# The first layer of narrow chunks: one float32 product or three float32r products of two-part operands

## What was changed

Narrow chunks copy the two float32r parts of the first-layer weights as wide ones do (on ScalarE for one expert, on VectorE for the other), make a float32r part of their transposed tokens on ScalarE and the remainder on VectorE, and run three float32r matmuls of 128 columns per half of an expert's hidden features, where one float32 matmul of 128 columns stood. Wide chunks are as before. The number of matmul calls in `up` of a narrow chunk goes from 4 to 12.

```diff
-                skip = LEFT_OUT[tiles(c)]
+                skip = HID
                 if skip:
                     act.activation(w1buf[:, m, s], w1_hl[:, bass.ds(e, 1)].rearrange("p o w c -> p (o w) c"), ACT.Copy)
                 return act.activation(wbuf[:, m, s, skip:PACK],
...
-                act.activation(xsT[:, c % 2, 0], ps_xs[xs_bank(c)], ACT.Copy).then_inc(s_xsT, 1)
+                size = tiles(c) * P
+                act.activation(xsT[:, c % 2, 0, 0:size], ps_xs[xs_bank(c)][:, 0:size], ACT.Copy).then_inc(s_xsT, 1)
...
-                    if tiles(c) == CJ:
-                        chunk_xT(c)
+                    chunk_xT(c)
...
             def low_part(c):
                 t = c % 2
-                if tiles(c) < CJ:
-                    dve.wait_ge(s_psxs, c + 1)
-                    if c >= 2:
-                        dve.wait_ge(s_h, c - 1)
-                    dve.tensor_copy(xsT_narrow[:, t], ps_xs[xs_bank(c)][:, 0:P]).then_inc(s_xsL, 1)
-                    return
-                dve.wait_ge(s_xsT, wide_chunks(c))
-                dve.tensor_tensor(xsT[:, t, 1], ps_xs[xs_bank(c)], xsT[:, t, 0].bitcast(F32), ALU.subtract)\
-                    .then_inc(s_xsL, 1)
+                size = tiles(c) * P
+                dve.wait_ge(s_xsT, c + 1)
+                dve.tensor_tensor(xsT[:, t, 1, 0:size], ps_xs[xs_bank(c)][:, 0:size], xsT[:, t, 0, 0:size].bitcast(F32),
+                                  ALU.subtract).then_inc(s_xsL, 1)
...
                 for s in range(2):
                     for h in range(HT):
-                        if tiles(c) < CJ:
-                            last = pe.matmul(ps_h[t][s][:, h, 0:P], wbuf[:, m, s, h * P:(h + 1) * P],
-                                             xsT_narrow[:, t], start=True, stop=True)
-                            continue
-
                         for w, v in ((0, 0), (0, 1), (1, 0)):
-                            last = pe.matmul(ps_h[t][s][:, h], w1buf[:, m, s, w, h * P:(h + 1) * P],
-                                             xsT[:, t, v], start=w + v == 0, stop=w == 1)
+                            last = pe.matmul(ps_h[t][s][:, h, 0:size], w1buf[:, m, s, w, h * P:(h + 1) * P],
+                                             xsT[:, t, v, 0:size], start=w + v == 0, stop=w == 1)
```

More of the change, by code:

```diff
@@ L57 @@
 PADS = 14
-LEFT_OUT = {CJ: HID, 1: 0}
 ROW = 132
@@ L122, in xs_bank @@
     return 0 if c < FREE7 else c % 2
-def wide_chunks(c):
-    return sum(tiles(i) == CJ for i in range(c + 1))
 def scattered(c):
@@ L263, in build @@
         xsT = sb("xsT", [P, 2, 2, C], F32R)
-        xsT_narrow = sb("xsT_narrow", [P, 2, P])
         xb = sb("xb", [P, BUFS, CJ, P])
@@ L979, in first_weights @@
             def first_weights(c, e):
-                m, skip = c % BUFS, LEFT_OUT[tiles(c)]
+                m, skip = c % BUFS, HID
                 if c >= BUFS:
@@ L1275, in up @@
             def up(c):
-                t, m = c % 2, c % BUFS
+                t, m, size = c % 2, c % BUFS, tiles(c) * P
                 if c == 0:
```

## The program it belongs to

```python
xs  = layernorm(x)                                        # 128 features per token
idx = top_k(xs @ Wg + bg, 2)                              # 2 of 8 experts
h   = gelu(xs @ W1[e] + b1[e])                            # first layer, 128 -> 256, e in idx
out = x + xs + sum over e in idx of (h @ W2[e] + b2[e])   # second layer, 256 -> 128
```

## Where the time went without the edit

| what | value |
|---|---|
| median of the runs | 485.24 us |
| profiled execution, its own time | 484.72 us |
| its span | 482.8 us |
| PE busy | 446.9 us (93%) |
| ACT busy | 361.1 us (75%) |
| DVE busy | 372.9 us (77%) |
| copies of one expert's two-part first-layer weights on ScalarE, L564, x66 | 643 ns each |
| float32 copies of narrow chunks' tokens on VectorE, L1031, in the timeline | 0.27 to 0.28 us each |

### Profiler output for the unedited kernel

How to read it: one execution, slowest core, us unless ns; L and a number is a source line. 1 busy time by engine, 2 the same in 40 slices (tenths; PEclk the granted TensorE clock), 3 DMA queues, 4 the chain that set the end, 5 groups by cost and what they waited for, 6 DMA issues and landing times.

```text
span 482.8 us, 12975 instructions
## 1 busy us (share of the span) xinstructions
PE 446.9 (93%) x3750; PEld 423.1 (88%) x3750; DVE 372.9 (77%) x1541; ACT 361.1 (75%) x981; POOL 301.7 (62%) x303
## 2 busy tenths in 40 slices
PE   4999999999999896875999999999999999999994
PEld 3878888888888786875999999999999999999994
DVE  3599999999999988847876777777777677777761
ACT  3777787887787776762777788787887887878863
POOL 0564777777776756677655665656656555666564
PEclk9999999999999998995999999999999999999998
DMA  7954766775554312222222222222222222222110
GB/s 228 311 120 138 229 209 185 210 227 166 165 155 139 98 41 79 72 83 73 79 68 78 67 65 72 79 76 67 75 66 73 76 72 77 64 67 75 56 42 5
DMA packets 66901, 52.22 MB, mean 108 GB/s; under 512 B 10680, under 2 KB 62530, under 8 KB 66832
## 3 DMA queue, kind: packets, MB, share of 16 engines
q1 hardware_dynamic: 56736, 34.19, 25.7%
q0 software_dynamic: 9088, 17.07, 9.8%
q10 hardware_dynamic: 1008, 0.14, 0.2%
HBM read 30.53 MB, written 22.66 MB: 110 GB/s over the span
## 4 chain that ended last, share of the span: by engine, by line
PE 61%; DVE 29%; issue 4%; POOL 2%; DMA 1%; ACT 1%; DVEq 1%; POOLq 0%; ACTq 0%
PE bank L1310 26%; PE bank L1296 17%; DVE row L707 6%; PE bank L1291 5%; PE bank L1272 3%; DVE pr L677 3%; PE bank L1214 3%; DVE st L684 3%; DVE st L715 2%; PE bank L1195 2%; POOL rows_by_group L479 1%; PE bank L1250 1%; DVE row L722 1%; DVE onehot L851 1%; PE bank L1222 1%
## 5 line engine op out<-in xcount | busy, mean ns | idle before, releaser
L488 POOL DMA_INDIRECT out_rows<-ob,out_ids x156 | 160.2, 1027 | 103.3 <-DVE ob L1043 54.5
L583 ACT ACTIVATE gT<-bank,wbuf 128x256 f32<-128x256 f32 (+1 forms) x368 | 132.5, 443 | 56.1 <-PE bank L1296 39.5
L479 POOL DMA_INDIRECT rows_by_group<-row,pos x128 | 126.0, 984 | 57.4 <-issue 39.6
L1310 PE MATMUL bank<-wbuf,gT 128*128 128x128 f32 x1248 | 155.9, 276 | 0.4 <-ACT gT L583 0.4
L1310 PEld LDWEIGHTS bank<-wbuf,gT 128*128 128x128 f32 x1248 | 148.6, 193 | 0.6 <-ACT gT L583 0.6
L1296 PE MATMUL bank<-xsT,w1buf 128*128 128x256 f32 x768 | 107.4, 289 | 0.0
L1043 DVE TENSOR_TENSOR ob<-bank,xb 128x256 f32<-128x256 f32 (+1 forms) x92 | 35.3, 384 | 79.1 <-PE bank L1310 69.7
L1296 PEld LDWEIGHTS bank<-xsT,w1buf 128*128 128x128 f32 x768 | 95.9, 190 | 0.2
L518 ACT ACTIVATE gz<-xin,bias,rstd 128x128 f32<-128x128 f32 x128 | 52.4, 481 | 0.0
L1009 DVE SCALAR_TENSOR_TENSOR xb<-rows,b_pair 128x128 f32<-128x128 f32 x156 | 48.3, 342 | 0.0
L994 DVE TENSOR_SCALAR xs<-rows 128x128 f32<-128x128 f32 x156 | 48.3, 356 | 0.0
(11 more groups left out here) (147 smaller groups left out, 657.6 us busy)
## 6 DMA issues: line engine op xcount, KB each, us to landing
rows<-rows_by_group SPq DMA_DIRECT2D x64, 132.0 KB
xin<-in_x SPq DMA_DIRECT2D x32, 256.0 KB, 3.8
ain<-in_adj SPq DMA_DIRECT2D x32, 256.0 KB, 4.2
rows_by_group<-pad_rows SPq DMA_DIRECT2D x14, 264.0 KB, 4.6
out_rows<-ob,out_ids POOLq DMA_INDIRECT x156
rows_by_group<-row,pos POOLq DMA_INDIRECT x128, 3.1
rows<-rows_by_group SPq DMA_DIRECT2D x28, 66.0 KB
experts<-in_L_ffn_W SPq DMA_DIRECT2D x1, 1024.0 KB, 7.6
```

Source lines behind the costliest of these rows:

```text
L479: pool.indirect_dma_start(rows_dram, bass.IndirectOffsetOnAxis(ap=pos[:, pair % 4, g:g + 1], axis=0), row[:, r, b, E:E + ROW], None).then_ ...
L488: pool.indirect_dma_start(out, bass.IndirectOffsetOnAxis(ap=out_ids[:, c % (2 * BUFS), j:j + 1], axis=0), ob[:, m, j], None, bounds_check= ...
L583: last = act.activation(gT[:, t, s, h, 0:size], ps_h[t][s][:, h, 0:size], ACT.Gelu, bias=wbuf[:, m, s, PACK - HT + h:PACK - HT + h + 1])
L1310: last = pe.matmul(ps_y[t][:, j], gT[:, t, s, h, j * P:(j + 1) * P], wbuf[:, m, s, HID + h * P:HID + (h + 1) * P], start=s + h == 0, stop= ...
```

## On the chip

Run time went up by 2.4%.

The changed kernel takes 496.59 us in the median of four runs (496.41 to 496.95), against 485.25 us in four runs of the kernel before. The ratio is 1.0243, with a 95% interval of 1.0226 to 1.0259: 11.3 us more. The profiled execution took 496.44 us with a span of 494.4 us, 11.6 us above the 482.8 us of before.

A forecast was written before the change was run, and what follows sets the result against it. The prediction took TensorE as the bound, with work added on other engines hidden in their slack. Its 0.44 to 0.51 us more for each of 28 narrow chunks, 12 to 14 us, led to 498.7 us, range 490 to 536.

The forecast's parts named there:

- TensorE bounds the stage: From 300 to 350 us TensorE is busy all 50.00 us, so a change of `up` reaches the end nearly whole.
- Halving the columns hardly shortens a float32r product: Narrow `up`: the weight load is the floor, so twelve products of 128 columns need 1.33 to 1.48 us.
- 0.44 to 0.51 us more for each of 28 narrow chunks: Narrow `up`: twelve products need 1.33 to 1.48 us against 0.89 to 0.97 for eight; 12 to 14 us.
- All 28 narrow chunks at the same price: Whole kernel: each of the 28 narrow chunks adds the same 0.44 to 0.51 us, 12 to 14 us.
- ScalarE's added 0.7 us per narrow chunk: ScalarE copies in narrow chunks: some seven in 50 us make 5 us, hidden within its slack of 9.6.
- The upper end of the range: Narrow `up`: short float32r products run as two instructions each, 24 at 0.111 us make 2.67 us; end near 535 us.
- The way to faster: Narrow `up`: twelve products at bf16 spacing take 0.87 us, not 0.97; end near 482.4 us; chance of faster 0.09.

## Looking back

### Why the prediction was right, and where its sizes were off

The main cause: a narrow chunk's first layer now takes twelve weight loads in place of eight, and at this width the load paces TensorE, which has no gap in the stage. With each of the twelve products cut to 64 token columns, the kernel took 497.24 us, as long as the changed kernel's 496.59; with each weight load cut from 128 to 32 columns, it took 481.82 us; with the same token columns carried by eight loads, and the sum of their two halves left out, 485.87 us. The trace shows the mechanism at one narrow chunk: 0.89 us for the first layer before, 1.34 us after, 0.111 and 0.112 us per load. The load being what paces TensorE is shown by these runs together; only its separation from the number of output rows, which shrank with it, is argued from products of another type.

- **TensorE bounds the stage, so what it does longer goes into the end.** Right. From 300 to 350 us it is busy for 50.00 us before and after, and the period of three chunks grew from 8.74 to 9.19 us.
- **Halving the columns hardly shortens a float32r product, because the load of the weights is its floor.** Right. Twelve products took 1.41 us with 256 columns, 1.34 with 128, and the loads were as far apart with 64 as with 128. The prediction inferred this from the mean of a four-byte load, 188 ns against 102 ns for bf16, 86 ns apart. The spacings are less far apart, 0.112 us against 0.063 for seven bf16 products of the kernel before; those have as many output rows, so the rows do not make the 0.112 us. With loads of 32 four-byte columns, 109 ns long, the float32r products came every 0.064 us. The Trainium skill, on its page "TensorE: Matmul & The Clock Gate", section "LDWEIGHTS (loading the stationary operand)", gives a load as its columns over 1.2 in ns, which by estimate is 107 ns for 128 columns and 80 ns for the difference of 96. For these four-byte weights the trace agrees, with 112 ns between loads and 188 - 109 = 79 ns for the difference.
- **0.44 to 0.51 us more for each of 28 narrow chunks, 12 to 14 us.** The mechanism held; the term was taken too large, by using 0.123 us per load as the upper spacing. That figure divides the time from the start of the first load to the end of the last one by their number, and so counts the last load's full length. From start to start the wide chunk has 0.118 us and the narrow one 0.112, and the eight float32 products before had 0.111, so 256 columns of float32r and 128 of float32 were not quite alike, as the prediction read them. The term measures 0.45 us in the stage, 12.6 us over 28 chunks; the median moved by 11.3 us, and 485.24 + 13.5 = 498.7 us missed by 2.1.
- **All 28 narrow chunks at the same price.** A further 0.35 us of the 2.1 came from the last ones. Four narrow chunks follow each other at the end, and there the kernel before was not free of gaps: the timeline of before has a weight load at 469.19 us that waited 0.32 us for nothing that the profile shows. From the fourth-last to the last narrow `up` the loads ran from 466.95 to 472.87 us, 5.92 us; after, from 477.19 to 484.11, 6.92 us. That is 1.00 us more for three steps, where three times 0.45 are 1.35. Another 0.48 us is luck: in the profiled execution of after the first narrow `up` began at 263.15 us in place of 263.63, behind a stretch of 225 to 250 us in which the granted clock was 0.99 in place of 0.96. What is left of the 2.1, some 0.4 us, stays open.
- **ScalarE's added 0.7 us per narrow chunk, 5 us of its slack in 50, does not show.** Right that it does not show; the size was too large. With all copies of the change in place but one float32 product per half of the hidden features, the kernel took 485.36 us, a ratio of 1.0006 (0.9994 to 1.0018) to the kernel before. Singly the copies take 0.65 us for the two-part weights and 0.29 for the tokens, less 0.65 - 0.43 for the shorter float32 copy, 0.72 us. But they partly overlap their neighbours: in that kernel six periods, with six narrow chunks, had ScalarE busy for 44.76 us of 52.44, against 42.65 before, 0.35 us more for each. The prediction also counted seven narrow chunks in 50 us, where periods of 8.74 us make not quite six.
- **The upper end of the range, two instructions for each short float32r product, near 535 us.** It did not happen: twelve records stand in the trace and not twenty-four. No row of before showed a float32r product of fewer than 256 columns, so the range had to hold it.
- **The way to faster, the spacing of short bf16 products.** It did not happen with 128 columns of four-byte weights. With 32 columns of them the spacing was 0.064 us and the kernel took 481.82 us, below the time before and near the 482.4 us given for that way: its price was sound, and its condition, the spacing of the bf16 products, is what was not met.

### What to carry to other kernels

Where TensorE has no gap, count the weight loads of a change before its columns: here products of 64 and of 128 columns cost the same 0.11 us, and only fewer loads or shorter ones moved the time. Splitting an operand into three products cost time at 128 columns, 1.34 us against 0.89. At 256 columns the twelve loads take 1.41 us, nearly the same for twice the work; no run sets float32 products of that width against them. Products that share weights are worth joining into one with their moving operands side by side: that alone took the changed kernel from 496.59 to 485.87 us, no faster than the kernel before, and here a sum of two halves would still have to be added.

### What the runs showed of the hardware

Two products in a row with the same weights load them twice: the high part of the weights meets both parts of the tokens, and twelve loads stand in the trace for eight different operands. Float32r and float32 products have nearly the same spacing when both load 128 columns of weights and pass 128 columns: 0.112 and 0.111 us. And spacings of different products add up: with the same tokens carried by eight loads, a pair of products of 256 and 128 columns takes 0.23 us, the sum of 0.118 and 0.112 us as measured apart.

The Trainium skill, "TensorE: Matmul & The Clock Gate", section "Back-to-back issue gap", says that the spacing of matmuls in a stream of loads and products is set by both together, and gives about 81 ns for 128 columns. The trace agrees that the load counts, as shorter loads brought twelve float32r products of 128 columns from 112 to 64 ns each; against the 81 ns, the 112 ns measured with loads of 128 columns decide here.
